# Rotary products summed before the transposes, and the order of work changed in two attention stages of a four-stage kernel

## Chip, cores and metric

One Trainium2 chip, one of its cores. The metric is the device time of one execution in microseconds (us); lower is better. Engines are called PE (TensorE, the matmul engine, with PEld for its weight loads), DVE (VectorE), ACT (ScalarE), POOL (GpSimd) and SP (SyncE, which issues most DMAs).

## What is computed

The input is 16 sequences of 256 tokens and 128 features. Four stages follow one another, each with a residual and a layer norm around it: a linear attention (a), a local transformer of two layers (b), a causal attention with 16 heads (c), and a mixture of 8 experts (d). The change touches b and c. Their core in the reference, cut to what matters:

```
# local transformer, each of 2 layers: 8 heads of 64, window 64
q = l2norm(q) * qs;  k = l2norm(k) * ksc
q = q * cos * scale + rotate_half(q) * sin * scale      # rotary
k = k * cos / scale + rotate_half(k) * sin / scale
sim = einsum('bhwid,bhwjd->bhwij', bq, bk)              # masked, softmax, times v, times wo
x = x + o @ wo                                          # then a feed-forward with gelu

# causal attention: 16 heads of 64, 256 tokens
a = softmax(where(causal, -inf, q k^T * scale));  y = (a v) @ w_o
```

## The kernel before, in words

Each engine has its own program, written out by hand; engines meet only at semaphores. Loops run over sequences, two per pass of a hardware loop.

**Local attention (`local_transformer`).** Per layer, `over_local` runs a start, then for each sequence `s` four slots `p` = 0 to 3, one per pair of heads, then a drain. `g` numbers the pairs. In a slot PE does `score(g)` (three groups of products into two banks of PSUM), `turn(g - 2)` (six transposes of normalised probabilities, banks 5 and 7), `weigh(g - 3)` (probabilities times values, bank 6), and, by slot, one more thing: in slots 0 and 2 `turn_rotated` for one of the two 128-token tiles of the next sequence, and `project` (q and k of a tile, banks 0 and 1); in slot 1 `project_o` (bank 7); in slot 3 `values` (banks 5 and 7). DVE takes the maxima of the scores, copies bank 7 out, makes `unit_k` and `rotate_q`; ACT does the exponentials, squares and roots, and copies bank 5 and 6 out; POOL makes `rotate_k` and multiplies the probabilities by the inverse sums (`normalise`). `rot_q[j]` and `rot_k[j]` each hold two 128x512 halves: the product with the cosine table in half 0, the product of the swapped input with the sine table in half 1. The two are added by PE: `turn_rotated` transposes both halves into the same place of PSUM, the second accumulating onto the first (L632), so 2 halves x 4 chunks for q and as many for k. `five` and `two` are the channels of banks 5 and 7: `ch.filling()` waits until what was last written to the bank has been read.

**Causal attention (`causal_attention`).** Eight slots per sequence, one per pair of heads. In each slot PE does `score(g)`, `project(g + 1)`, `weigh(g - 3)`, `turn_prob(g - 2)`. Work for the next sequence `s + 1` lies between: POOL's `sum_z` adds the two parts of the input (slot 0, ahead of `normalise`), PE's `turn_z` transposes it at the end of slot 0, DVE's `z_stats` and `z_normed` (slots 1 and 2) make `x2`, PE's `turn_x2` transposes it in the middle of slot 3, ACT's `high` and DVE's `low` split it in two parts, and PE's `values(s + 1, 0)` at the end of slot 3 needs them. Work for the sequence before: `project_o`, `residual`, `r_normed` make `x3`; PE's `turn_x3` at the end of slot 6, ACT's `take_x3` in slot 7, then PE's `values(s + 1, 3)` in the same bank (7, MISC), which waits for that, then `route`. POOL also stores the rows of `x3` and sends them off by indirect DMAs (`send` in slots 6 and 7, `store` in slot 7). `exponentials` is ACT's work on the scores, `normalise` POOL's on the probabilities.

Semaphores of the first stage are cleared by POOL at the start of the causal stage (`M.done_with`), since their numbers are used again there.

Of the kernel before, what the change touches and what calls it, by code (L numbers as in the profile page):

```python
# [10 lines left out]
ALU = mybir.AluOpType  # L11
# [93 lines left out]
def linear_attention(nc, M, dram):  # L105
# [4 lines left out]
    with ctx:  # L110
# [34 lines left out]
        M.done_with = [kv_made, q_made, kv_biased, k_silu, q_silu, halves, squares, q_norm2, k_norm2, norms, k_scaled, states, state_ready, out_made, o_var, o_rstd, o_normed, o_turned, o_fea_ready, f_made, r_var, r_rstd, x1_ready, x1_turned, x1_stored, biased, spare] + own_v + own_a  # L145
# [282 lines left out]
def local_transformer(nc, M, dram):  # L428

    ctx = ExitStack()  # L430
    with ctx:
# [41 lines left out]
        spare = sem("b_spare")  # L473
        c_w_steps = sem("b_c_w_steps")
# [58 lines left out]
        def _(pool):  # L533
            for s in (h_ready, k_rotated, normed):
                pool.sem_inc(s, C)
# [14 lines left out]
            def rotate_k(l, s, u, j):  # L550
                pool.wait_ge(k_unit_ready, C + tile(l, s, j) + 1)
                gate(pool, spare)
                nc.gpsimd.tensor_tensor(by_head(rot_k[j][:, 0, :]), by_head(k_unit[:, :]), table(l, 2, j), ALU.mult)  # L553
                for t in range(2):
                    nc.gpsimd.tensor_tensor(half_heads(rot_k[j][:, 1, :], t), half_heads(k_unit[:, :], 1 - t), table_half(l, 3, j, t), ALU.mult)
                nc.gpsimd.tensor_copy(q_scale[u][:, j, :], root[j][:, 0:LO_H]).then_inc(k_rotated, 1)
# [52 lines left out]
        def _(pe):  # L609
# [16 lines left out]
            def turn_rotated(l, s, j):  # L626
                for src, ch, b, sig, made in ((rot_q[j], five, 5, five_filled, q_rotated), (rot_k[j], two, 7, two_filled, k_rotated)):
                    pe.wait_ge(made, C + tile(l, s, j) + 1)
                    ch.filling()
                    for c in range(CH):  # L630
                        for w in range(2):
                            last = mm(bank(b)[:, c * P:(c + 1) * P], src[:, w, c * P:(c + 1) * P], M.ident[:, :], is_transpose=True,  # L632
                                      start=(w == 0), stop=(w == 1))
                    last.then_inc(sig, 1)
# [58 lines left out]
            def slot(l, s, u, p, at):  # L693
                n = l * SEQ + s
                g, c = n * PAIRS + p, u * PAIRS + p
                if p == 0:
                    five.at(five_before(l, s, at))
                    two.at(two_before(l, s, at))
                    turned[0], turned[1] = [None, five.uses - 1], [None, two.uses - 1]
                    behind = 1 if at == 0 else 2  # L700
                    pe.wait_ge(five_read, C + five.uses - behind)
                    pe.wait_ge(two_read, C + two.uses - behind)
                score(g, u, p)
                if exists(at, p, 2):
                    turn(g - 2, c - 2)
                if exists(at, p, 3):
                    if p == 3:
                        weigh(g - 3, u, 0, 0)
                    else:
                        weigh(g - 3, 1 - u, p + 1, 0)  # L710
                if p in (0, 2) and coming(at, 1):
                    turn_rotated(l, s + 1, p // 2)
                if p == 0 and coming(at, 1):
                    project(l, s + 1, 1 - u, 1)
                if p == 2 and coming(at, 2):
                    project(l, s + 2, u, 0)
                if p == 1 and exists(at, 0, 2 * PAIRS):
                    project_o(l, n - 2, u)
                if p == 3 and coming(at, 1):
                    values(l, s + 1, 1 - u)  # L720
# [168 lines left out]
        def _(dve):  # L889
# [16 lines left out]
            own_s, own_m, own_h = (Steps(dve, s, 1) for s in (own_squares, own_max, own_hn))  # L906
# [13 lines left out]
            def rotate_q(l, s, j):  # L920
                v.tensor_tensor(by_head(rot_q[j][:, 0, :]), by_head(bank(0)), table(l, 0, j), ALU.mult)
                for t in range(2):
                    last = v.tensor_tensor(half_heads(rot_q[j][:, 1, :], t), half_heads(bank(0), 1 - t), table_half(l, 1, j, t), ALU.mult)  # L923
                last.then_inc(q_rotated, 1)
# [43 lines left out]
            def slot(l, s, u, p, at):  # L968
# [11 lines left out]
                if ahead and not coming(at, ahead[0]):  # L980
                    ahead = None
                if ahead:
                    sums(l, s + ahead[0], ahead[1])
                if exists(at, p, 2):
                    take_turned(c - 2)
# [231 lines left out]
def causal_attention(nc, M, dram):  # L1217
# [3 lines left out]
    with ctx:  # L1221
# [38 lines left out]
        nothing = lambda *a: None  # L1260

# [16 lines left out]
        def _(pool):  # L1278
# [38 lines left out]
            def slot(s, u, p, first, last, older):  # L1317
                g = s * PAIRS + p
                if p == 0 and not last:
                    sum_z(s + 1)  # L1320
                normalise(g, p)
                if p == 3 and not last:
# [24 lines left out]
        def _(pe):  # L1347
# [117 lines left out]
            def slot(s, u, p, first, last, older):  # L1465
# [10 lines left out]
                if p == 3 and not last:  # L1476
                    turn_x2(s + 1, 1 - u)
# [12 lines left out]
                if p == 0 and not last:  # L1490
                    turn_z(s + 1, False)
                if p == 3 and not last:
# [33 lines left out]
        def _(act):  # L1526
# [54 lines left out]
            def slot(s, u, p, first, last, older):  # L1581
                g = s * PAIRS + p
                exponentials(g, p)
# [4 lines left out]
                if p == 3 and not last:  # L1588
                    high(s + 1, 1 - u)
                if p == 7 and not first:  # L1590
                    take_x3(s - 1)
# [852 lines left out]
```

## Time and profile before

| | us |
|---|---|
| median of 3 runs | 2268.21 |
| lowest and highest | 2266.06, 2271.18 |
| the profiled execution | 2268.99 |
| its span, first to last instruction | 2267.1 |

| part of the profiled execution | from, to (us) |
|---|---|
| linear attention (a) | 0 to 214 |
| local attention, layer 0 | 214 to 640 |
| feed-forward, layer 0 | 640 to 757 |
| local attention, layer 1 | 757 to 1169 |
| feed-forward, layer 1 | 1169 to 1277 |
| causal attention (c) | 1277 to 2037 |
| experts (d) | 2037 to 2267 |

In rows of instructions "L632" is line 632 of the kernel. In a timeline each row gives start, duration, engine, line, what is written from what, and how many instructions were merged (x8); in brackets stands how long the engine sat idle before, and whose work ended that. In a table of windows, PEclk is the clock of TensorE granted to it, as a share of its full 2.4 GHz.

### The profile page before, as it was taken

Reading aid. Unit: us, or ns where it says so; the run is one execution under the profiler, and the core shown is the slowest. Engines: PE = TensorE matmul, PEld = TensorE weight load, DVE = VectorE, ACT = ScalarE, POOL = GpSimd, SP = SyncE. Lnnn points to the kernel's source line nnn. Section 1 sums busy time; section 2 is a strip of 40 time slices with the busy share of each in tenths; the row PEclk is TensorE's granted clock in tenths of the full one; section 3 lists DMA queues with packets and bytes.
Section 4 is the critical chain, followed back from the end, with each engine's and each line's share of the span. In section 5 each row is a group of like instructions: output and inputs, shape, how many; then the busy total and the mean of one; then the engine's idle time right before and its main releaser. Section 6 shows DMA issues by size and latency. Waiting matters only on the chain. (4 is left out here: it accounts for less than half of the span.)

```text
span 2267.1 us, 43092 instructions
## 1 busy us (share of the span) xinstructions
PE 1838.2 (81%) x11614; PEld 1239.9 (55%) x11615; DVE 1298.8 (57%) x3761; ACT 1115.8 (49%) x3629; POOL 978.4 (43%) x1371
## 2 busy tenths in 40 slices
PE   4665788888889598888889688788887888879991
PEld 2543455555544355555553366566665666658881
DVE  4775566666633366666643346555555555576675
ACT  3443466655652266556553255454454444544444
POOL 0001344444410244444440186666566665664432
PEclk8776899999999799999999899999999999999995
DMA  3004993000000000000000200000000000002213
GB/s 109 28 19 60 122 120 40 0 0 0 1 5 0 11 1 0 0 0 0 0 1 0 79 1 3 10 5 6 5 7 9 5 6 5 8 13 60 55 54 117
DMA packets 67469, 54.84 MB, mean 24 GB/s; under 512 B 6656, under 2 KB 61312, under 8 KB 66816
## 3 DMA queue, kind: packets, MB, share of 16 engines
q1 hardware_dynamic: 62976, 44.38, 12.0%
q0 software_dynamic: 4352, 8.95, 1.2%
q8 instruction: 42, 0.69, 0.1%
q14 instruction: 99, 0.81, 0.1%
HBM read 42.28 MB, written 28.48 MB: 31 GB/s over the span
## 5 line engine op out<-in xcount | busy, mean ns | idle before, releaser
L553 POOL TENSOR_TENSOR b_rot<-b_k_unit,b_tables 128x512 f32<-128x512 f32 x64 | 81.6, 1274 | 380.7 <-DVE b_k_unit L918 241.5
L632 PE MATMUL banks<-ident,b_rot 128*128 128x128 f32 x1024 | 148.8, 293 | 64.0 <-DVE b_rot L923 37.4
L808 ACT ACTIVATE b_prob<-banks,b_neg,b_q_scale 128x128 f32<-128x128 f32 x256 | 115.8, 452 | 120.8 <-DVE b_neg L954 120.8
L632 PEld LDWEIGHTS banks<-ident,b_rot 128*128 128x128 f32 x1024 | 118.1, 149 | 95.4 <-issue 55.0
L1670 DVE TENSOR_REDUCE c_neg<-banks 128x1 f32<-128x128 f32 x256 | 72.4, 283 | 168.6 <-PE banks L1401 153.7
L1314 POOL TENSOR_SCALAR c_prob<-c_prob,c_inv_sum 128x128 f32<-128x128 f32 x128 | 77.3, 604 | 168.4 <-DVE c_inv_sum L1676 168.3
L1553 ACT ACTIVATE c_prob<-banks,c_neg 128x128 f32<-128x128 f32 x128 | 46.8, 366 | 204.4 <-DVE c_neg L1671 204.4
L623 PE MATMUL banks<-b_wqkv,b_h 128*128 x256 | 125.7, 615 | 15.4 <-POOL b_h L548 8.6
L810 ACT ACTIVATE b_prob<-banks,b_neg,b_q_scale 128x192 f32<-128x192 f32 x256 | 128.8, 503 | 0.0
L1681 DVE COPY c_prob_t<-banks 128x384 f32<-128x384 f32 x128 | 71.2, 556 | 92.1 <-PE banks L1411 87.1
L799 ACT ACTIVATE b_prob_t<-banks 128x384 f32<-128x384 f32 x128 | 62.7, 490 | 120.5 <-PE banks L660 120.2
L952 DVE TENSOR_REDUCE b_mx<-banks 128x2 f32<-128x256 f32 x128 | 53.7, 419 | 118.0 <-PE banks L652 118.0
L1424 PE MATMUL banks<-c_prob_t,c_v 128*64 128x256 f32 (+1 forms) x1024 | 117.9, 353 | 4.1 <-issue 3.8
L1315 POOL TENSOR_SCALAR c_prob<-c_prob,c_inv_sum 128x256 f32<-128x256 f32 x128 | 117.9, 921 | 0.0
L660 PE MATMUL banks<-ident,b_prob 128*128 128x128 f32 x768 | 112.2, 282 | 1.0 <-DVE xb L940 0.6
L672 PE MATMUL banks<-b_prob_t,b_v 128*64 128x256 f32 (+1 forms) x1024 | 111.5, 339 | 1.3 <-ACT b_o_fea L815 1.1
L2186 POOL DMA_INDIRECT expert_answers<-d_y,d_x_row x72 | 69.0, 958 | 100.6 <-ACT d_y L2003 98.2
L562 POOL TENSOR_TENSOR b_prob<-b_prob,b_inv_sum 128x256 f32<-128x256 f32 x128 | 78.5, 613 | 75.1 <-DVE b_inv_sum L944 68.4
L1671 DVE TENSOR_REDUCE c_neg<-banks 128x1 f32<-128x256 f32 x256 | 105.9, 414 | 0.0
L563 POOL TENSOR_TENSOR b_prob<-b_prob,b_inv_sum 128x384 f32<-128x384 f32 x128 | 105.9, 827 | 0.0
L780 ACT ACTIVATE b_sq<-banks 128x1024 f32<-128x1024 f32 x64 | 65.5, 1023 | 67.8 <-PE banks L623 67.8
L660 PEld LDWEIGHTS banks<-ident,b_prob 128*128 128x128 f32 x768 | 81.9, 141 | 30.1 <-issue 27.8
(354 smaller groups left out, 5374.5 us busy)
## 6 DMA issues: line engine op xcount, KB each, us to landing
expert_rows<-in_pad SPq DMA_DIRECT2D x8, 2064.0 KB, 47.2
d_x_row<-expert_rows SPq DMA_DIRECT2D x72, 64.5 KB, 1.9
d_w<-in_d_w SPq DMA_DIRECT2D x2, 2048.0 KB, 10.3
x_fea<-in_x_fea SPq DMA_DIRECT2D x16, 128.0 KB, 2.3
x_tok<-in_x SPq DMA_DIRECT2D x16, 128.0 KB, 2.3
out_x<-d_res SPq DMA_DIRECT2D x8, 256.0 KB, 2.3
b_wqkv<-in_b_wqkv SPq DMA_DIRECT2D x1, 1536.0 KB, 8.4
d_w<-in_c_w SPq DMA_DIRECT2D x1, 1536.0 KB, 11.8
```

The costliest lines, as they stand in the source:

```text
L553: nc.gpsimd.tensor_tensor(by_head(rot_k[j][:, 0, :]), by_head(k_unit[:, :]), table(l, 2, j), ALU.mult)
L562: nc.gpsimd.tensor_tensor(own[:, :, 0:P], own[:, :, 0:P], heads_wide(inv[:, :, 0], P), ALU.mult)
L563: nc.gpsimd.tensor_tensor(own[:, :, PW - S1:PW], own[:, :, PW - S1:PW], heads_wide(inv[:, :, 1], S1), ALU.mult).then_inc(normed, 1)
L623: last = mm(bank(part), h_fea[u][:, j * P:(j + 1) * P], M.b_wqkv[:, l, part * INNER:(part + 1) * INNER], start=True, stop=True)
L632: last = mm(bank(b)[:, c * P:(c + 1) * P], src[:, w, c * P:(c + 1) * P], M.ident[:, :], is_transpose=True, start=(w == 0), stop=(w == 1))
L660: last = nc.tensor.transpose(bank(b)[:, t * P:(t + 1) * P], prob[c % 4][:, k, t * P:(t + 1) * P], M.ident[:, :])
L672: last = mm(bank(6)[rows, j * P:TOK], v_tok[u][:, j, vc], prob_t[p % 2][k][:, j * TOK:j * P + TOK], start=(j == 0), stop=(j == TILES - 1))
L808: a(own_p[:, k, 0:P], bank(b)[:, 0:P], ACT.Exp, bias=own_n[:, k, 0:1], scale=q_scale[u][:, 0, 2 * p + k:2 * p + k + 1], accum_out=own_s[:, ...
L810: a(own_p[:, k, PW - S1:PW], bank(b)[:, P:P + S1], ACT.Exp, bias=own_n[:, k, 1:2], scale=q_scale[u][:, 1, 2 * p + k:2 * p + k + 1], accum_ ...
L1315: nc.gpsimd.tensor_scalar(own[:, P:PW], own[:, P:PW], inv_sum[p % 2][:, k, 1:2], None, ALU.mult).then_inc(S["normed"], 1)
L1424: last = mm(bank(OUT)[rows, j * P:TOK], v_tok[u][:, j, vc], prob_t[p % 2][k][:, j * TOK:j * P + TOK], start=(j == 0), stop=(j == TILES - 1))
L1671: v.tensor_reduce(neg[p % 2][k][:, 1:2], bank(b)[:, P:PW], AX, ALU.max, negate=True).then_inc(S["neg_ready"], 1)
```

## The change

In the local attention, DVE adds the two halves of `rot_q` and POOL those of `rot_k`, each into half 0, after a wait on the engine's own products (two new semaphores); PE then transposes half 0 alone. PE's `turn_rotated` comes after `project` in its slot, and DVE's `take_turned` ahead of `sums`. In the causal attention, POOL's `sum_z` is done four slots earlier (slot 4 of the sequence two before), PE's `turn_x2` at the end of slot 2, and ACT's `high` and `take_x3` ahead of the exponentials of their slot. Four more semaphores are cleared at the start of the causal stage.

```diff
-        M.done_with = [kv_made, ..., biased, spare] + own_v + own_a
+        M.done_with = [kv_made, ..., biased, spare] + own_v + own_a + x_fea_loaded + x_tok_loaded
...
+        k_parts, own_rotated = sem("b_k_parts"), sem("b_own_rotated")
...
                 for t in range(2):
-                    nc.gpsimd.tensor_tensor(half_heads(rot_k[j][:, 1, :], t), half_heads(k_unit[:, :], 1 - t), table_half(l, 3, j, t), ALU.mult)
-                nc.gpsimd.tensor_copy(q_scale[u][:, j, :], root[j][:, 0:LO_H]).then_inc(k_rotated, 1)
+                    last = nc.gpsimd.tensor_tensor(half_heads(rot_k[j][:, 1, :], t), half_heads(k_unit[:, :], 1 - t), table_half(l, 3, j, t), ALU.mult)
+                last.then_inc(k_parts, 1)
+                nc.gpsimd.tensor_copy(q_scale[u][:, j, :], root[j][:, 0:LO_H])
+                pool.wait_ge(k_parts, C + tile(l, s, j) + 1)
+                gate(pool, spare)
+                nc.gpsimd.tensor_tensor(rot_k[j][:, 0, :], rot_k[j][:, 0, :], rot_k[j][:, 1, :], ALU.add).then_inc(k_rotated, 1)
...
                     for c in range(CH):
-                        for w in range(2):
-                            last = mm(bank(b)[:, c * P:(c + 1) * P], src[:, w, c * P:(c + 1) * P], M.ident[:, :], is_transpose=True,
-                                      start=(w == 0), stop=(w == 1))
+                        last = nc.tensor.transpose(bank(b)[:, c * P:(c + 1) * P], src[:, 0, c * P:(c + 1) * P], M.ident[:, :])
...
-                if p in (0, 2) and coming(at, 1):
-                    turn_rotated(l, s + 1, p // 2)
                 if p == 0 and coming(at, 1):
                     project(l, s + 1, 1 - u, 1)
                 if p == 2 and coming(at, 2):
                     project(l, s + 2, u, 0)
+                if p in (0, 2) and coming(at, 1):
+                    turn_rotated(l, s + 1, p // 2)
...
                 v.tensor_tensor(by_head(rot_q[j][:, 0, :]), by_head(bank(0)), table(l, 0, j), ALU.mult)
+                own_r.at(tile(l, s, j))
                 for t in range(2):
                     last = v.tensor_tensor(half_heads(rot_q[j][:, 1, :], t), half_heads(bank(0), 1 - t), table_half(l, 1, j, t), ALU.mult)
-                last.then_inc(q_rotated, 1)
+                own_r.link(last)
+                v.tensor_tensor(rot_q[j][:, 0, :], rot_q[j][:, 0, :], rot_q[j][:, 1, :], ALU.add).then_inc(q_rotated, 1)
...
+                if exists(at, p, 2):
+                    take_turned(c - 2)
                 if ahead:
                     sums(l, s + ahead[0], ahead[1])
-                if exists(at, p, 2):
-                    take_turned(c - 2)
```

And in the causal attention (POOL, PE and ACT in turn):

```diff
+        nearly = lambda s: isinstance(s, int) and s >= SEQ - 2
...
-                if p == 0 and not last:
+                if p == 0 and first:
                     sum_z(s + 1)
                 normalise(g, p)
+                if p == 4 and not nearly(s):
+                    sum_z(s + 2)
...
-                if p == 3 and not last:
-                    turn_x2(s + 1, 1 - u)
...
                 if p == 0 and not last:
                     turn_z(s + 1, False)
+                if p == 2 and not last:
+                    turn_x2(s + 1, 1 - u)
...
+                if p == 3 and not last:
+                    high(s + 1, 1 - u)
+                if p == 7 and not first:
+                    take_x3(s - 1)
                 exponentials(g, p)
...
-                if p == 3 and not last:
-                    high(s + 1, 1 - u)
-                if p == 7 and not first:
-                    take_x3(s - 1)
```

## Rows read from the trace of the kernel before

**Rows 1.** Busy time: PE, PEld, DVE, ACT, POOL; then PEclk, DMA, GB/s

```profile
214.00:640.00 426.00, 361.54 (x2334) 228.44 (x2336) 255.13 (x574) 244.40 (x781) 189.33 (x287) 0.97 0.43 41
...
1277.00:2037.00 760.00, 637.81 (x4764) 461.65 (x4764) 431.90 (x1540) 368.63 (x1456) 486.36 (x677) 0.93 0.03 11
```

**Rows 2.** Waits of PE, local attention, 300 to 600: us, times, longest

```profile
PE banks L681 <- DVE b_prob_t L936: 17.6, 12, 1.5
PE banks L632 <- DVE b_prob_t L936: 11.1, 17, 0.8
PE banks L639 <- DVE b_prob_t L936: 5.6, 12, 0.5
```

**Rows 3.** Timeline of PE over one sequence of the local attention

```profile
451.85 0.43 PE L646 MATMUL banks<-masks 128*128 128x320 bf16 x2
...
456.15 1.99 PE L681 MATMUL banks<-b_o_fea,b_wo 128*128 128x256 f32 x8 [1.51 <-DVE b_prob_t L936]
457.98 0.43 PE L646 MATMUL banks<-masks 128*128 128x320 bf16 x2
...
462.88 1.09 PE L632 MATMUL banks<-ident,b_rot 128*128 128x128 f32 x8 [0.83 <-DVE b_prob_t L936]
463.81 1.88 PE L623 MATMUL banks<-b_wqkv,b_h 128*128 x4
465.53 0.44 PE L646 MATMUL banks<-masks 128*128 128x320 bf16 x2
...
470.81 0.43 PE L646 MATMUL banks<-masks 128*128 128x320 bf16 x2
...
477.30 0.44 PE L646 MATMUL banks<-masks 128*128 128x320 bf16 x2
```

**Rows 4.** Timeline of DVE in slots 1 and 2 of that sequence

```profile
454.19 1.22 DVE L911 TENSOR_REDUCE b_ss<-b_sq 128x16 f32<-128x1024 f32 x1
...
461.66 0.70 DVE L954 SCALAR_TENSOR_TENSOR b_neg<-b_mx,b_q_scale 128x4 f32<-128x4 f32 x1
```

**Rows 5.** Timeline of POOL in slot 2 of that sequence

```profile
459.69 1.27 POOL L553 TENSOR_TENSOR b_rot<-b_k_unit,b_tables 128x512 f32<-128x512 f32 x1 [6.62 <-DVE b_k_unit L918]
460.94 1.40 POOL L555 TENSOR_TENSOR b_rot<-b_k_unit,b_tables 128x256 f32<-128x256 f32 x2
```

**Rows 6.** Groups by line, whole span: busy us, mean ns; idle before

```profile
L2330 DVE TENSOR_TENSOR a_wkv<-a_wkv,ident 128x512 f32<-128x512 f32 x1 | 0.7, 691 | 8.4 <-DMA a_bo<-in_a_bo 8.4
```

**Rows 7.** Waits of PE, causal attention, 1350 to 1950 us

```profile
PE banks L1370 <- POOL c_z L1284: 52.4, 13, 4.3
PE banks L1353 <- ACT center L1569: 19.8, 13, 1.5
PE banks L1353 <- DVE c_x_lo L1659: 16.5, 13, 1.4
```

**Rows 8.** Timeline of PE, causal attention: slot 2; later turn_z and slot 1

```profile
1525.85 0.38 PE L1394 MATMUL banks<-masks 128*128 128x256 bf16 x2
...
1529.43 0.38 PE L1394 MATMUL banks<-masks 128*128 128x256 bf16 x2
...
1566.72 0.68 PE L1370 MATMUL banks<-ident,c_z 128*128 128x128 f32 x2 [4.18 <-POOL c_z L1284]
...
1573.48 0.38 PE L1394 MATMUL banks<-masks 128*128 128x256 bf16 x2
```

**Rows 9.** Busy time after that wait, columns as in rows 1

```profile
1566.60:1573.20 6.60, 6.48 (x30) 4.43 (x31) 2.96 (x13) 2.10 (x9) 2.82 (x4) 0.50 0.00 0
```

**Rows 10.** Timeline of POOL, causal attention, probabilities of slots 6 to 0

```profile
1552.48 0.60 POOL L1314 TENSOR_SCALAR b_w<-b_w,c_inv_sum 128x128 f32<-128x128 f32 x1 [0.95 <-DVE c_inv_sum L1676]
...
1565.74 0.74 POOL L1284 TENSOR_TENSOR c_z<-xb 128x256 f32 x1
...
1568.51 0.91 POOL L1315 TENSOR_SCALAR c_prob<-c_prob,c_inv_sum 128x256 f32<-128x256 f32 x1
```

**Rows 11.** Waits of DVE in the causal attention, 1350 to 1950 us

```profile
DVE c_neg L1670 <- issue: 14.9, 5, 3.0
```

More of the change, by code:

```diff
@@ L144, in linear_attention @@
         own_a = [sem(f"a_scalar_steps{k}") for k in range(3)]
-        M.done_with = [kv_made, q_made, kv_biased, k_silu, q_silu, halves, squares, q_norm2, k_norm2, norms, k_scaled, states, state_ready, out_made, o_var, o_rstd, o_normed, o_turned, o_fea_ready, f_made, r_var, r_rstd, x1_ready, x1_turned, x1_stored, biased, spare] + own_v + own_a
+        M.done_with = [kv_made, q_made, kv_biased, k_silu, q_silu, halves, squares, q_norm2, k_norm2, norms, k_scaled, states, state_ready, out_made, o_var, o_rstd, o_normed, o_turned, o_fea_ready, f_made, r_var, r_rstd, x1_ready, x1_turned, x1_stored, biased, spare] + own_v + own_a + x_fea_loaded + x_tok_loaded
         K0 = lambda u: 2 * u
@@ L533, in _ @@
         def _(pool):
-            for s in (h_ready, k_rotated, normed):
+            for s in (h_ready, k_rotated, k_parts, normed):
                 pool.sem_inc(s, C)
@@ L905, in _ @@
             two = Channel(dve, two_filled, two_read)
-            own_s, own_m, own_h = (Steps(dve, s, 1) for s in (own_squares, own_max, own_hn))
+            own_s, own_m, own_h, own_r = (Steps(dve, s, 1) for s in (own_squares, own_max, own_hn, own_rotated))
             def sums(l, s, j):
```

## The prediction

> **What bounds the kernel now.** I read first the busy times by stage, since the change touches two stages and the mean over the span would mix them. In the first local attention PE is busy for 361.5 of 426 us at a granted clock of 0.97, DVE for 255.1, ACT for 244.4 and POOL for 189.3; in the causal attention PE for 637.8 of 760 us at 0.93, POOL for 486.4 and DVE for 431.9 [rows 1]. No other engine comes near PE, so both stages go by PE's program and by the places where it stands still. Those are what the second view, PE's waits, shows. In 300 us of local attention, 12 sequences, it waits 17.6 us ahead of project_o, 11.1 us ahead of the k transposes and 5.6 us ahead of the values, each time for DVE's copy out of bank 7 [rows 2]. In 600 us of causal attention it waits 13 times for POOL's z, 52.4 us in all, 13 times for ACT's take_x3, 19.8 us, and 13 times for DVE's low part of x2, 16.5 us [rows 7]. The third view, the timelines, gives the length of each slot: the reader is to look at the starts of the mask products (L646 locally, L1394 in the causal stage), each of which opens a slot.
>
> **The change in the causal attention.** It adds no arithmetic there; it only moves steps.
>
> *sum_z.* PE's turn_z at the end of slot 0 waits 4.18 us [rows 8], because POOL gets to z last: probabilities, store and sends of slots 6 and 7 come first, and z is done from 1565.74 on, right ahead of the probabilities of slot 0 [rows 10]. Done four slots before, z is ready long ago. The 52.4 us go. The waits of the first two sequences I leave as they are: there POOL is behind with a cast of weights, and PE would meet the lack of probabilities instead.
>
> *The clock.* In the 6.6 us after that wait the granted clock is 0.50, that is 1.2 GHz [rows 9]; it fell after PE had stood still for 4.18 us, and not after the waits of 1.3 to 1.5 us of rows 7. From turn_z to the end of slot 1 PE takes 1573.48 - 1566.72 = 6.76 us [rows 8]. At full clock a slot of the same work takes 1529.43 - 1525.85 = 3.58 us [rows 8], and the two transposes some 0.23 (eight of this shape take 463.81 - 462.88 = 0.93 us [rows 3]). So a stretch at half clock costs 6.76 - 3.81 = 2.95 us. How many there are: a mean of 0.93 over 760 us [rows 1] is 0.14 x 760 = 106 us at half; some 30 of those I put down to the start and the weight cast, which leaves 76 / 6.7 = 11 stretches, and 11 x 2.95 = 33 us. They go if no wait of that length is left.
>
> *take_x3.* It moves ahead of exponentials which themselves wait for the maxima, so it costs ACT nothing, and PE's values(s + 1, 3) finds the bank read. 13 x 1.52 us in the window, 20 us in all.
>
> *turn_x2 and high.* x2 is ready about when PE ends slot 2, so turn_x2 there will wait some 0.25 us (from where z_normed ends; an estimate), but ACT and DVE then have the whole of slot 3. Of 16.5 / 13 = 1.27 us I take 1.0 as won, over 15 sequences less one: 14 us. Were both waits to stay it would be 0, with no wait at all 19.
>
> *What is late next.* Two things. DVE loses up to 3.0 us before the first maxima after its loop's branch, 14.9 us in 5 times, put down to issue [rows 11]; some 0.9 of each is ordinary, and half of the rest is now covered by the long wait. PE's next score would have to wait some 1.0 us for it, 6 or 7 times: 6 us. And POOL: from the probabilities of slot 6 to those of slot 0 it has work from 1552.48 to 1569.42 [rows 10], less z 16.2 us, in which there is one short pause. PE, with its waits gone, asks for the last of these in slot 2: three slots later, of 3.58 us at least [rows 8] and with transposes and values more in slots 7 and 0, and some 2.9 us into the slot. That is 13.6 us at least and by my estimate 15.5, so POOL is just in time or just late; I take off 0.5 us per sequence, 6 us. Ends: 0 and 25.
>
> Sum for this stage: 52 + 33 + 20 + 14 - 6 - 6 = 107 us.
>
> **The change in the local attention.** A sequence now takes 477.30 - 451.85 = 25.45 us, in slots 1, 2, 3 and 0 of 6.13, 7.55, 5.28 and 6.49 us [rows 3].
>
> *Removed:* per tile 8 of 16 transposes, 0.93 us, twice per sequence, 1.9 us, all on PE.
>
> *Added:* per tile one sum on DVE and one on POOL. DVE's own nearest row is a sum of two 128x512 arrays of SBUF, 0.69 us [rows 6]; spaced one after the other some 0.6. POOL's product of 128x512 took 1.27 us [rows 5], and its sum of the same size and two inputs I take at that. Neither engine lacks time (DVE 255 + 20 of 426, POOL 189 + 41); what counts is who waits. Queued behind DVE's sum are the maxima of the slot, and behind them ACT's exponentials; behind POOL's sum its probabilities of the slot before. PE's project now waits for q_rotated and is ahead of the transposes.
>
> *The two engines in each other's way.* POOL works on rot_k while DVE makes rot_q. DVE's small product b_neg, which reads two arrays of SBUF, has four elements per partition and yet took 0.70 us, and ended just as POOL's products did [rows 4, 5]. The new sum reads two arrays of SBUF, and is issued about when POOL goes from its first to its second product. I bound its wait by 0 and by the 1.40 us of both later products [rows 5], and take 0.7 us or less, half of that, after which POOL is the one to wait. The Trainium skill, page SBUF — State Buffer, section "Who interferes with whom", says that a DVE instruction with two SBUF inputs contends with a GpSimd one that reads SBUF, and that the later of the two blocks until the other has finished; by that rule, the 0.70 us of b_neg agrees, and the sum would cost the full rest of POOL's product each time (rival 1).
>
> *Slot 1.* take_turned comes ahead of the reduction of 1.22 us [rows 4], so the wait of 1.51 us ahead of project_o [rows 3] shrinks to about 0.15: slot 4.75 us. ACT's roots come 0.5 us later, under PE's work.
> *Slot 2.* Some 2.8 us of scores, turns and weights (slot 0's 6.49 us less project's 465.53 - 463.81 = 1.72 and 16 transposes), then project waits until q_rotated, about 3.3 to 4.7 us after the slot's start, takes 1.72, and 8 transposes 0.93; the k sum is done about 6.2 us after it. With POOL held up once by DVE's sum the slot is 6.85 us, against 7.55. Ends: 6.3 and 7.6.
> *Slot 3.* The wait of 5.6 / 12 = 0.47 us [rows 2] goes: 4.8 us.
> *Slot 0.* PE had no wait here. The maxima start one sum later, b_neg can be held by POOL's new sum for up to 1.27 us, the exponentials end later, and bank 5 is read only after them, so that the next slot's turns come late. 7.4 us with this carried over, against 6.49. Ends: 6.7 and 7.7.
> Together 23.8 us, a gain of 1.6; I take 1.5. Ends 2.4 and 0.4, from the ends of the slots with some of each.
>
> Over 2 x 15 sequences 45 us. The starts of the two layers, where each tile goes through DVE and POOL with PE waiting, lose 1 us each: 43 us. DVE's and POOL's semaphores, and the four more clears ahead of a wait for a DMA, cost nothing that shows.
>
> **Sum.** 107 + 43 = 150 us from the profiled execution's 2268.99 us (a span of 2267.1 and 1.9 around it, 0.8 above the median): 2119 us.
>
> **Rivals.**
> 1. *The shared path of DVE and POOL eats the local gain.* Each DVE sum waits out both of POOL's products (1.4 us), each b_neg POOL's sum. Slots 2 and 0 then last 7.6 and 7.7, and with the gains of slots 1 and 3 the sequence falls by 0.4 us or less: 0 to 12 us locally instead of 43, time 2155. For it: the length of b_neg. Against: the sum is issued near the end of a POOL product. Chance 0.2.
> 2. *POOL becomes the bound of the causal stage.* If its 16.2 us come too late by 2 us per sequence, and PE stands long enough for the clock to fall again, the stage wins only the waits less 12 x 2, and no clock: 52 + 20 + 14 - 30 = 56 us, time 2268.99 - 56 - 43 = 2170. For it: how closely the numbers meet. Chance 0.12.
> 3. *More than forecast:* local slots at their better ends (2.4 us per sequence, 70 us) and no loss to POOL or to DVE's branch (119): 2080. Chance 0.13.
> 4. *Slower.* The rotation slots become a chain: DVE's sum behind POOL's two products, b_neg behind POOL's sum, exponentials behind both, and PE's project, moved ahead, stands behind the first. At 1.4 + 1.27 + 0.6 us twice per sequence, with none of it under PE's work, this is 6.5 us less the 1.9 of transposes and the 1.8 of waits in slots 1 and 3: 2.8 us per sequence, 84 us. It decides only if the causal stage wins less than 84, as in rival 2 with POOL later by 4 us: then some 2290. Chance 0.02.
>
> **How the numbers follow.** The forecast's chance is 0.53. The range has to reach into rivals 1, 2 and 3: 2080 to 2178 us. Below it lie the better halves of rival 3, above it rival 4 and the worse part of rival 2, less than 2 in 10 together. About 0.2% (4.5 us) is what a measurement of this kernel can tell from no change. All cases but the last are faster by far more than that: faster 0.96, same 0.01, slower 0.03.
>
> **What would show it.** In the causal stage of the changed kernel: no wait of turn_z for z, none of values for take_x3, a granted clock near 1.00 where it is 0.93, sequences of some 38.5 us; POOL's busy share near 0.8. If waits of the transposes for POOL's probabilities stand there with 2 us or more per sequence, rival 2 holds. In the local stage: transposes down to 8 per tile, 12 x 0.15 us left ahead of project_o, PE waiting ahead of L623 for DVE's sum instead; the sum's own duration tells rival 1 (0.69 us alone, over 1.3 when held), and sequences of 23.9 us. The forecast is wrong if the local sequence stays above 25 us, or if the clock in the causal stage still falls once per sequence.

## The result and the profile after

The changed kernel takes 2142.11 us (2139.93 to 2143.85, 4 runs) against 2268.05 us (2266.06 to 2271.18): a ratio of 0.9438, 95% interval 0.9425 to 0.9452. The forecast was 2119, the range 2080 to 2178. The profiled execution took 2143.31 us, its span is 2141.3. Medians of before differ by a few microseconds between chips (2268 to 2272), so the runs below are compared by their ratios to it.

By stage, read from PE's first and last products of each (before, after):

| | before | after | gain | forecast |
|---|---|---|---|---|
| local attention, layer 0 | 432.4 | 422.5 | 9.9 | |
| local attention, layer 1 | 432.2 | 421.9 | 10.3 | |
| both layers | | | 20.2 | 43 |
| causal, first sequence to last | 689.1 | 583.9 | 105.2 | 107 |

So the causal half came as forecast, and the local half brought less than half of its sum. Busy time by stage, columns as in [rows 1] (the last stretch is the steady part of the causal attention):

```profile
214.00:640.00 426.00, 350.40 (x2120) 209.56 (x2121) 300.38 (x608) 240.39 (x785) 244.12 (x318) 0.95 0.38 42
...
1330.00:1880.00 550.00, 531.82 (x4233) 389.59 (x4231) 385.68 (x1355) 322.39 (x1285) 422.06 (x604) 1.00 0.02 8
```

In the causal stretch the granted clock is 1.00 (0.93 over the stage before, [rows 1]), PE is busy for 531.8 of 550 us and POOL for 422.1, 77%. PE's waits there, which answer to [rows 7]:

```profile
PE banks L1402 <- DVE c_qk L1672: 7.4, 5, 1.7
PE banks L1384 <- DVE c_x L1653: 4.5, 12, 0.6
...
PE banks L1419 <- POOL c_prob L1321: 0.8, 4, 0.2
```

Waits for z, for take_x3 and for the low part of x2 are gone. PE's turn_x2 (L1384) meets x2 0.4 us too early each time, POOL's probabilities are late by 0.8 us in 550 us, and the score waits five times for DVE's copy of q and k (L1672), which is late each time DVE has gone through its loop's branch. A sequence takes 39.0 us, before 47.3.

In the local attention PE's waits from 300 to 600 us, which answer to [rows 2]:

```profile
PE banks L628 <- DVE b_rot L929: 14.8, 25, 1.0
PE banks L663 <- ACT b_v L798: 12.2, 13, 1.0
PE banks L663 <- ACT b_q_fea L794: 6.5, 13, 0.5
PE banks L636 <- POOL b_rot L561: 4.5, 12, 0.4
```

Before, PE waited 34 us in this stretch for DVE's copy out of bank 7 [rows 2]. Those waits are gone, and 38 us of new ones stand there: project (L628) for DVE's sum, the turns (L663) for ACT's copies out of bank 5, the k transposes (L636) for POOL's sum. One sequence in PE's timeline, which answers to [rows 3]:

```profile
454.41 0.43 PE L649 MATMUL banks<-masks 128*128 128x320 bf16 x2
...
458.05 1.98 PE L628 MATMUL banks<-b_wqkv,b_h 128*128 x4 [0.85 <-DVE b_rot L929]
...
460.84 0.65 PE L636 MATMUL banks<-ident,b_rot 128*128 128x128 f32 x4 [0.37 <-POOL b_rot L561]
461.33 0.43 PE L649 MATMUL banks<-masks 128*128 128x320 bf16 x2
```

Slot 2 is 461.33 - 454.41 = 6.92 us long. As means over nine sequences in mid-layer, slots 1, 2, 3 and 0 take 5.13, 6.92, 4.54 and 7.32 us, 23.9 together; the forecast had 4.75, 6.85, 4.8 and 7.4, 23.8. Ten sequences in mid-layer took 255.1 us before and take 239.1 now. DVE and POOL in slot 0 and in slot 2 (DVE's two rows of slot 0, then one of slot 2; POOL's likewise):

```profile
445.09 1.01 DVE L929 TENSOR_TENSOR b_rot<-b_rot 128x512 f32<-128x512 f32 x1
...
446.93 1.22 DVE L959 SCALAR_TENSOR_TENSOR b_neg<-b_mx,b_q_scale 128x4 f32<-128x4 f32 x1
...
457.30 0.69 DVE L929 TENSOR_TENSOR b_rot<-b_rot 128x512 f32<-128x512 f32 x1
```

```profile
444.82 1.86 POOL L556 TENSOR_TENSOR b_rot<-b_k_unit,b_tables 128x256 f32<-128x256 f32 x2
...
446.87 1.26 POOL L561 TENSOR_TENSOR b_rot<-b_rot 128x512 f32<-128x512 f32 x1
...
457.36 1.90 POOL L556 TENSOR_TENSOR b_rot<-b_k_unit,b_tables 128x256 f32<-128x256 f32 x2
```

POOL's two products together take 1.86 and 1.90 us where they took 1.40 [rows 5], both times beside DVE's sum. In slot 2 the sum starts 0.06 us ahead of the products and takes 0.69 us, no longer than the free one of [rows 6]; in slot 0 it is issued 0.27 us behind the first product and takes 1.01, and the second product waits in its turn. In slot 0 b_neg, issued 0.06 us after POOL's sum, ends with it: 1.22 us for four elements per partition. The rule that the prediction took from the Trainium skill, page SBUF — State Buffer, section "Who interferes with whom", fits the trace here.

Then the start of a layer, from the first project to the first score. Before:

```profile
214.92 3.55 PE L623 MATMUL banks<-b_wqkv,b_h 128*128 x4 [8.59 <-POOL b_h L548]
223.86 3.74 PE L632 MATMUL banks<-ident,b_rot 128*128 128x128 f32 x16 [5.39 <-DVE b_rot L923]
227.40 2.36 PE L623 MATMUL banks<-b_wqkv,b_h 128*128 x4
234.89 3.72 PE L632 MATMUL banks<-ident,b_rot 128*128 128x128 f32 x16 [5.13 <-DVE b_rot L923]
...
242.06 0.44 PE L646 MATMUL banks<-masks 128*128 128x320 bf16 x2
```

and after:

```profile
214.22 3.78 PE L628 MATMUL banks<-b_wqkv,b_h 128*128 x4 [8.32 <-POOL b_h L549]
224.21 1.11 PE L636 MATMUL banks<-ident,b_rot 128*128 128x128 f32 x4 [6.22 <-DVE b_rot L929]
226.92 1.11 PE L636 MATMUL banks<-ident,b_rot 128*128 128x128 f32 x4 [1.60 <-POOL b_rot L561]
227.83 3.62 PE L628 MATMUL banks<-b_wqkv,b_h 128*128 x4
237.40 1.11 PE L636 MATMUL banks<-ident,b_rot 128*128 128x128 f32 x4 [5.95 <-DVE b_rot L929]
240.10 1.11 PE L636 MATMUL banks<-ident,b_rot 128*128 128x128 f32 x4 [1.59 <-POOL b_rot L561]
241.01 3.62 PE L642 MATMUL banks<-b_wqkv,b_h 128*128 x4
...
246.62 0.43 PE L649 MATMUL banks<-masks 128*128 128x320 bf16 x2
```

27.1 us became 32.4 (in layer 1 26.9 became 32.0). The waits for DVE are 0.8 us longer, a second one of 1.6 us for POOL stands in each tile, and the projects after them run at half clock to their end: 3.62 us, where 2.36 were enough before.

### The profile page after: what moved, and what is told of

It is laid out like the page before. It is cut to its first block and busy times, and to the rows that moved or that the text cites. A ratio compares the mean times of both kernels' runs of the same rounds, so it can differ in the third digit from the quotient of the medians.

```text
span 2141.3 us, 42285 instructions
## 1 busy us (share of the span) xinstructions
PE 1771.8 (83%) x11102; PEld 1175.2 (55%) x11103; DVE 1394.7 (65%) x3825; ACT 1103.0 (52%) x3629; POOL 1088.6 (51%) x1435
## 5 line engine op out<-in xcount | busy, mean ns | idle before, releaser
L628 PE MATMUL banks<-b_wqkv,b_h 128*128 x256 | 140.8, 677 | 59.4 <-DVE b_rot L929 44.5
L663 PE MATMUL banks<-ident,b_prob 128*128 128x128 f32 x768 | 113.8, 284 | 42.0 <-ACT b_v L798 26.4
L636 PE MATMUL banks<-ident,b_rot 128*128 128x128 f32 x512 | 86.1, 296 | 48.2 <-DVE b_rot L929 25.8
L663 PEld LDWEIGHTS banks<-ident,b_prob 128*128 128x128 f32 x768 | 83.1, 142 | 75.8 <-ACT b_v L798 34.6
L556 POOL TENSOR_TENSOR b_rot<-b_k_unit,b_tables 128x256 f32<-128x256 f32 x128 | 119.8, 956 | 0.0
L636 PEld LDWEIGHTS banks<-ident,b_rot 128*128 128x128 f32 x512 | 63.2, 150 | 101.9 <-issue 91.9
L1432 PE MATMUL banks<-c_prob_t,c_v 128*64 128x256 f32 (+1 forms) x1024 | 111.5, 338 | 4.1 <-issue 3.0
L628 PEld LDWEIGHTS banks<-b_wqkv,b_h 128*128 128x128 f32 x256 | 48.2, 209 | 112.6 <-DVE b_rot L929 58.9
L933 DVE COPY b_k_fea<-banks 128x512 f32<-128x512 f32 x64 | 44.3, 692 | 98.2 <-PE banks L636 98.2
```

The costliest lines, as they stand in the source:

```text
L556: last = nc.gpsimd.tensor_tensor(half_heads(rot_k[j][:, 1, :], t), half_heads(k_unit[:, :], 1 - t), table_half(l, 3, j, t), ALU.mult)
L628: last = mm(bank(part), h_fea[u][:, j * P:(j + 1) * P], M.b_wqkv[:, l, part * INNER:(part + 1) * INNER], start=True, stop=True)
L636: last = nc.tensor.transpose(bank(b)[:, c * P:(c + 1) * P], src[:, 0, c * P:(c + 1) * P], M.ident[:, :])
L663: last = nc.tensor.transpose(bank(b)[:, t * P:(t + 1) * P], prob[c % 4][:, k, t * P:(t + 1) * P], M.ident[:, :])
L1432: last = mm(bank(OUT)[rows, j * P:TOK], v_tok[u][:, j, vc], prob_t[p % 2][k][:, j * TOK:j * P + TOK], start=(j == 0), stop=(j == TILES - 1))
```

## Experiments

All kernels were timed beside the kernel before. "Sequence" is the mean of ten sequences in mid-layer of the local attention, from the starts of the mask products, and in the causal attention that of nine.

| run | local | causal | time | ratio to before (95%) |
|---|---|---|---|---|
| before | 25.5 | 47.3 | 2268 to 2272 | 1 |
| after | 23.9 | 39.0 | 2142.11 | 0.9438 (0.9425 to 0.9452) |
| c_only | 25.5 | 39.1 | 2163.31 | 0.9529 (0.9511 to 0.9548) |
| b_only | 23.9 | 47.4 | 2252.65 | 0.9916 (0.9896 to 0.9936) |
| z_only | 25.5 | 41.8 | 2202.08 | 0.9700 (0.9684 to 0.9717) |
| x_moves | 25.5 | 44.4 | 2234.82 | 0.9853 (0.9838 to 0.9868) |
| busy_wait | 25.5 | 45.1 | 2249.16 | 0.9903 (0.9887 to 0.9920) |
| no_sums | 23.3 | 39.2 | 2106.46 | 0.9269 (0.9252 to 0.9286) |
| q_sum | 23.6 | 39.3 | 2129.17 | 0.9385 (0.9371 to 0.9400) |
| k_sum | 22.8 | 39.2 | 2101.90 | 0.9270 (0.9254 to 0.9287) |
| start_plain | 24.0 | 39.2 | 2132.49 | 0.9411 (0.9391 to 0.9432) |
| pe_order | 28.8 | 39.0 | 2279.74 | 1.0036 (1.0025 to 1.0047) |
| sums_first | 25.0 | 39.0 | 2169.69 | 0.9554 (0.9537 to 0.9571) |
| k_sum_start | 22.8 | 39.0 | 2093.13 | 0.9215 (0.9200 to 0.9231) |

### The two halves alone

c_only is the kernel before with all of the causal moves, b_only with all of the local change.

> Only the moves in the causal attention; the local attention is as before. By the stages of the two traces the causal stage fell by 105 us (first mask product to last: 689.1 to 583.9 us) and everything else by 21. Theory (the stages do not act on each other): 2268 - 105 = 2163 us, within 3. Rival (part of the causal gain comes from what the local attention leaves behind, clock or queues): over 2170 or under 2155.

> Only the local attention's change, the causal attention as before. Theory: 2 x 10 us less, 2247 us, in which the 10 whole sequences in the middle of each layer give 16.0 us and the edges of the layer (start, first three and last sequences) take 6 back. Rival (the moves are independent only in the trace): under 2240 or over 2255.

The halves win 4.7% and 0.8%, together 5.5% of the 5.6% measured, so within the intervals they don't touch each other. c_only confirms the causal sum; b_only shows that the local shortfall is made in the local stage itself, with the same slot lengths as in the changed kernel.

### Inside the causal half

z_only: POOL's sum_z four slots earlier, nothing else.

```diff
-                if p == 0 and not last:
+                if p == 0 and first:
                     sum_z(s + 1)
                 normalise(g, p)
+                if p == 4 and not nearly(s):
+                    sum_z(s + 2)
```

> In the causal attention, of the moves only sum_z is done four slots earlier; turn_x2, high and take_x3 stay, the local attention as before. Theory: the waits for z (52 us) and the half-clock stretches after them (33 us) go, less 6 to 10 us for DVE's branch, which gets exposed: 2268 - 77 = 2191 us, a granted clock of 1.00 in the middle of the stage. Rival (the clock falls without that wait too): some 30 us more, 2221 us.

x_moves: the rest of the causal moves (turn_x2 at the end of slot 2, high and take_x3 ahead of the exponentials), with z late as before.

> The kernel before with the other causal moves alone: PE's turn_x2 at the end of slot 2, ACT's high and take_x3 ahead of the exponentials of their slot; POOL's sum_z stays in slot 0, the local stage is as before. Additive theory: 13 x 1.52 us of waits for take_x3 and some 1.0 us for x2 in 14 sequences go, 20 + 14 us, while the 4.2 us wait for z and the half clock after it stay: sequences of 44.9 us (47.26 before), time 2269 - 34 = 2235. Rival, not additive: POOL's chain from the probabilities of slot 6 to those of slot 0 sets the period as long as z is in it, so what the two waits give back comes up again as a longer wait for z: sequences of 46 to 47 us, a wait for z of over 5 us, time 2250 to 2265.

busy_wait: the kernel before, with 28 transposes of the identity into bank 7 ahead of the wait for z, so that PE works while it waits.

```diff
-                pe.wait_ge(S["z_ready"], C + s + 1)
...
+                    for k in range(28):
+                        nc.tensor.transpose(bank(MISC)[:, 0:P], M.ident[:, :], M.ident[:, :])
+                pe.wait_ge(S["z_ready"], C + s + 1)
```

> The kernel before, but ahead of its wait for z PE transposes the identity 28 times into the bank that turn_z is about to fill (28 x 0.116 = 3.2 us of work nobody needs, within the wait of 4.2 us). z comes as late as before. Theory (the clock falls because PE stands still, and costs 2.95 us each of 11 to 12 times): clock 1.00 in the middle of the stage and 2268 - 33 = 2235 us. Rival 1 (the slow stretch costs nothing, other engines would take as long): 2268 us with the clock at 1.00. Rival 2 (transposes do not hold the clock up): it still falls, 2268 us or more.

PE's waits from 1350 us on, first z_only (to 1900), then x_moves (to 1950):

```profile
PE banks L1356 <- DVE c_x_lo L1662: 18.9, 14, 1.4
...
PE banks L1427 <- issue: 5.2, 13, 0.4
```

```profile
PE banks L1371 <- POOL c_z L1285: 60.3, 13, 5.2
```

From the first to the last sequence z_only takes 68.0 us less and x_moves 37.1, and together they would be 105.1, what the changed kernel won. So x_moves came as its additive theory said (2234.82 against 2235), though the wait for z grew from 4.0 to 4.6 us on average: slot 0 takes back 6.9 us over the 15 sequences, and slot 1, with shorter stretches at half clock, gives 7.1. That the two add up to the changed kernel so closely is in part luck: slot by slot they don't. Slots 0 and 3 win 41.8 and 19.6 us in z_only and x_moves together and 48.7 and 24.1 in the changed kernel, slot 1 wins 34.1 and there 25.6.

z_only won less than forecast (68 of 52 + 33 = 85, less the 6 for DVE's branch: 79). Two things took the rest: slot 0 is longer by 1.4 to 1.8 us in the five sequences in which DVE comes late after its branch, 8.1 us where 6 was taken off, and slot 3 is longer by 6.2 us in all. busy_wait shows the second too. The stretch after its idle transposes (the first of the 28 stands in the row before), then PE's next two waits in slot 3:

```profile
1519.82 3.11 PE L1369 MATMUL banks<-ident 128*128 128x128 f32 x27
1524.06 0.44 PE L1372 MATMUL banks<-ident,c_z 128*128 128x128 f32 x2 [1.13 <-POOL c_z L1284]
...
1527.89 0.38 PE L1396 MATMUL banks<-masks 128*128 128x256 bf16 x2
...
1534.03 0.87 PE L1426 MATMUL banks<-c_prob_t,c_v 128*64 128x256 f32 x8 [0.43 <-issue]
...
1537.29 0.50 PE L1353 MATMUL banks<-c_w_lo,c_x_hi 128*128 128x512 f32 x1 [1.36 <-DVE c_x_lo L1661]
```

```profile
1350.00:1950.00 600.00, 541.67 (x4359) 406.89 (x4358) 353.16 (x1271) 306.30 (x1221) 398.14 (x568) 1.00 0.02 6
```

The granted clock is 1.00 over the 600 us, and from turn_z to the end of slot 1 PE takes 1527.89 - 1524.06 = 3.83 us, as the prediction had reckoned (3.81) against 6.76 at half clock [rows 8]. Yet the kernel gains only 21 us by the medians and 16.8 in the trace from the first sequence to the last, not 33. The trace says where the rest went. Slot 1 gives 27.0 us, in the 12 sequences that had run at half clock there, and slot 0 of the same sequences 3.7. Against that stand 8.6 us in slot 0 of the first three sequences, where PE had waited for z for 0, 0 and 1.8 us, so that the idle transposes lengthen them; and slot 3, which grows from 6.1 to 6.6 us, 5.6 in all. Of its 0.5 us, 0.4 is a new wait ahead of weigh (L1426), and only 0.1 a longer one for the low part of x2: PE, faster in slot 1, comes to both earlier. The profile names no releaser for the first; DVE's copy of the turned probabilities, which weigh reads, ends 0.2 us before it. The clock's worth was thus nearly right (some 30 us gross), and a part of it is given back at the next waits.

The Trainium skill, page TensorE: Matmul & The Clock Gate, Part 4 (PE-mode transpose), says that transposes don't engage the full clock, as they don't count as work of PE in the same way. By that rule the clock would have fallen in busy_wait as before. The run speaks against it: with nothing but fp32 transposes in the wait the clock stayed at 1.00.

### The sums, a table of two by two

no_sums keeps only the new local orders and lets PE add both pairs of halves; q_sum keeps DVE's sum for q, k_sum POOL's for k. The diff of k_sum against the changed kernel; that of q_sum is its mirror image on POOL, no_sums has both:

```diff
-                        last = nc.tensor.transpose(bank(b)[:, c * P:(c + 1) * P], src[:, 0, c * P:(c + 1) * P], M.ident[:, :])
+                        parts = 2 if src is rot_q[j] else 1
+                        for w in range(parts):
+                            last = mm(bank(b)[:, c * P:(c + 1) * P], src[:, w, c * P:(c + 1) * P], M.ident[:, :], is_transpose=True,
+                                      start=(w == 0), stop=(w == parts - 1))
...
-                own_r.link(last)
-                v.tensor_tensor(rot_q[j][:, 0, :], rot_q[j][:, 0, :], rot_q[j][:, 1, :], ALU.add).then_inc(q_rotated, 1)
+                last.then_inc(q_rotated, 1)
```

> The changed kernel, but rot_k's halves are added by PE again (16 instead of 8 transposes for q and k, 12 in all per tile), and POOL makes no sum; DVE's sum for rot_q stays. Theory that the POOL sum holds DVE's b_neg and so the exponentials: b_neg after the rotation falls from a mean of 0.64 to about 0.3 us, slot 0 is shorter, and at the starts of the layers PE no longer waits 1.27 us twice for POOL's sum: sequences of 23.9 us or less in spite of 0.93 us more of transposes, starts some 2.5 us shorter, time 2135 to 2142. Rival, that PE's work alone counts: 30 x 0.93 us = 28 us slower, 2170.

> The changed kernel, but rot_q's halves are added by PE again and DVE makes no sum; POOL's sum for rot_k stays. Theory that DVE's sum is what PE's project waits for and what holds POOL's products: POOL's products of 128x256 fall from 0.96 to about 0.73 us, PE's wait for q_rotated ahead of project goes (14.8 us in 12 sequences), slots 2 and 0 keep their length although 8 transposes come back: sequences within 0.4 us of 23.9, time 2135 to 2150. Rival, that PE's work alone counts: 30 x 0.93 us = 28 us slower, 2170. Against q_sum this tells which of the two sums is worth what.

> The changed kernel without either sum: PE adds both pairs of halves again (16 transposes per tile), only the local orders are new (project ahead of the turns, take_turned ahead of sums), the causal stage as changed. With the changed kernel (23.9 us per sequence), q_sum (23.6) and k_sum (22.8) this closes a two by two table. Theory that the two sums only cost, and that each cost is its own: 23.6 + 22.8 - 23.9 = 22.5 us per sequence, the starts of the layers shorter too, time 2085 to 2095. Rival, that POOL's sum for k is worth the 8 transposes that it saves on PE, since it holds nobody while DVE makes no sum: 22.8 + 0.93 = 23.7 us, time 2125 to 2135. In between: about even, 2100 to 2110.

| sequence, us | q's halves added by PE | q's halves added by DVE |
|---|---|---|
| k's halves added by PE | 23.3 (no_sums) | 23.6 (q_sum) |
| k's halves added by POOL | 22.8 (k_sum) | 23.9 (after) |

k_sum, with eight transposes per sequence more on PE than the changed kernel, is 1.1 us per sequence faster and 1.8% in all. That is far from what I expected (within 0.4 us of 23.9, 2135 to 2150 us). Its waits of PE and its products on POOL, from 300 to 600 us:

```profile
PE banks L666 <- ACT b_v L801: 11.6, 12, 1.0
...
PE banks L638 <- POOL b_rot L561: 4.1, 13, 1.9
```

```profile
L556 POOL TENSOR_TENSOR b_rot<-b_k_unit,b_tables 128x256 f32<-128x256 f32 x50 | 35.2, 726 | 0.0
```

PE hardly waits ahead of project any more (14.8 us in the changed kernel), nor for bank 5 with q in it (6.5), and POOL's products are back at 726 ns. The same line of the changed kernel, then b_neg's there and in k_sum:

```profile
L556 POOL TENSOR_TENSOR b_rot<-b_k_unit,b_tables 128x256 f32<-128x256 f32 x50 | 46.9, 958 | 0.0
```

```profile
L959 DVE SCALAR_TENSOR_TENSOR b_neg<-b_mx,b_q_scale 128x4 f32<-128x4 f32 x50 | 32.0, 640 | 1.7
```

```profile
L960 DVE SCALAR_TENSOR_TENSOR b_neg<-b_mx,b_q_scale 128x4 f32<-128x4 f32 x53 | 24.4, 461 | 1.8
```

b_neg took 305 ns before. Without POOL's sum (q_sum) it takes 442, without any sum (no_sums) 464, and in k_sum, with POOL's sum, 461. So POOL's sum alone does not hold it up; both sums together do. In slot 0 b_neg takes 0.31 us in no_sums and in k_sum, 0.47 in q_sum, and 1.22 in the changed kernel. The new order accounts for nearly half of the growth: in slots 1 and 3 b_neg took 0.16 us before and takes 0.42 to 0.44 in all four kernels of the table. It is PE's order that does it, since in pe_order these two are back at 0.16 us. My expectation of 0.3 us for q_sum missed that, and its 2129.17 us lies below the 2135 to 2142 expected.

no_sums takes 2.2 us off the sequence, more than the changed kernel (1.6): the local gain is one of order. In time too: c_only has the same causal half and the old local stage, and no_sums is 2.7% faster than that (0.9269 against 0.9529), the changed kernel 1.0%. POOL's sum pays 0.5 us per sequence on its own, about half of the transposes it saves. DVE's sum never pays: it costs 0.3 us beside no sum of POOL's, 1.1 beside one. The two costs are not additive, as they would be if each sum only lengthened its own engine's work. The rows fit a mutual hold of DVE and POOL (the sum between POOL's products, b_neg behind POOL's sum), with PE's project and k transposes behind it. Of the 0.8 us by which the two costs don't add up, 0.4 stand in slot 0, where b_neg is held, and 0.2 each in slots 1 and 2; that b_neg causes the first is read from the traces and not shown by a run. Whether the k sum pays in total is open. The ratios are the same (0.9270 and 0.9269). In the traces k_sum's layers are shorter by 2.6 and 2.5 us, as their starts lose 3.3 and 3.1 of what the sequences win.

### The starts of the layers

start_plain is the changed kernel, but the tiles of each layer's first sequence are rotated as before the change. k_sum_start is the same with q's halves always added by PE.

> The changed kernel, but the two tiles that each layer starts with are rotated as before: no sums, both halves turned by PE. All later tiles as in the changed kernel. Theory that the start of a layer lost its 5.2 us to the sums (each tile goes through DVE and POOL with PE waiting): first scores 28 instead of 32.4 us after the first project, 2 x 4.4 us, less half clock afterwards, time 2133. Rival, that the order of project and turns and not the sums costs the start: then nothing or at most 1 us per layer comes back, 2140 to 2142.

> Both findings together: q's halves are always added by PE, k's by POOL, save in the two tiles that each layer starts with, where PE adds both. Theory, additive: k_sum's 2101.9 less what the k sums alone cost at the two starts; start_plain won 9.6 us with both sums gone there, q_sum's and k_sum's starts say about half of it belongs to the k sum, so 2097. Rival: the start is bound by DVE's chain then, nothing comes back, 2102.

The start of layer 0 in k_sum_start:

```profile
214.59 3.47 PE L634 MATMUL banks<-b_wqkv,b_h 128*128 x4 [8.85 <-POOL b_h L552]
...
241.63 0.43 PE L658 MATMUL banks<-masks 128*128 128x320 bf16 x2
```

27.0 us again. start_plain came to 2132.49 (forecast 2133; by the ratios 6 us less than the changed kernel, 10 by the medians): its first score stands 26.4 us after the first project, and the first three sequences take 73.7 us instead of 75.8. So the sums, not the order, cost the starts; by the times alone the case would be weak, as the intervals of start_plain and of the changed kernel overlap, and starts that nobody changed last 26.2 to 28.5 us in the other traces. With one sum the start of layer 0 takes 29.3 us (q_sum) and 30.3 (k_sum), so the two add up. k_sum_start is the fastest kernel of all, 7.8% below before and 2.4% below the changed kernel; against k_sum the start is worth 0.6%, more than the 5 us expected.

### The orders

pe_order puts turn_rotated ahead of project again, sums_first DVE's reduction ahead of its copy out of bank 7 again; all else as in the changed kernel.

> The changed kernel with PE's turn_rotated ahead of project again; both sums stay. Theory that the sums make this order necessary: the turns wait for DVE's and POOL's sums with nothing between, so project comes up to 2 us later, some 1 to 2 us per slot of two, sequences of 26 to 27.5 us, time 2205 to 2250. Rival, that the order does not matter, since project waits for DVE's sum in either: 23.9 us, 2142.

> The changed kernel with DVE's reduction of 1.2 us ahead of its copy out of bank 7 again, as before the change. Theory: the waits ahead of project_o (1.4 us) and ahead of values (0.5 us) come back once per sequence each, sequences of 25.5 to 25.8 us, time 2142 + 30 x 1.7 = 2193. Rival, that the slots are now bound by DVE's and ACT's chains and hide it: within 10 us of 2142.

PE's waits in pe_order from 300 to 600 us, and the granted clock there:

```profile
PE banks L636 <- POOL b_rot L561: 20.6, 10, 2.1
PE banks L636 <- DVE b_prob_t L941: 17.9, 10, 1.8
PE banks L636 <- DVE b_rot L929: 14.1, 21, 1.0
```

```profile
300.00:600.00 300.00, 237.07 (x1378) 140.74 (x1376) 189.74 (x397) 158.76 (x506) 158.37 (x207) 0.91 0.17 19
```

With the sums and the old order a sequence takes 28.8 us, and the whole kernel is 0.4% slower than before although its causal half wins 105 us. Each rotation slot is then a chain (sum, transposes, project) with nothing in it to cover the waits, and the clock falls besides, to 0.91 over the stretch. It went past my range of 26 to 27.5, which had no term for the clock. sums_first brings back the waits ahead of project_o and values:

```profile
PE banks L684 <- DVE b_prob_t L941: 14.2, 12, 1.2
...
PE banks L642 <- DVE b_prob_t L941: 7.2, 12, 0.6
```

That is 1.8 us per sequence, but it only costs 1.0 (2169.69 us against the 2193 expected), as slot 0 is shorter by 1.1 (6.24 us): the wait for bank 5 with v in it goes. So about half of what slots 1 and 3 win by DVE's new order is paid back in slot 0.

## Why the prediction was right in one half and too high in the other

**Bounds, and the causal half.** That PE and its waits set the end of both stages holds in every run. For the causal stage 107 us was forecast and 105.2 measured; the waits for z, take_x3 and x2 went, and the clock stays at 1.00. Inside the sum, errors of 3 to 6 us cancel. Over the 15 sequences from first to last, slots 0 and 1 win 48.7 and 25.6 us, 74.3 together; forecast for z, the clock and DVE's branch were 52 + 33 - 6 = 79. Slots 2 and 3, where turn_x2 and high moved, win 10.5 (forecast 14), slot 7 with take_x3 20.3 (20). *The clock*, 33 us, was nearly right: there were 12 stretches and not 11, but of 2.5 us and not 2.95 (2.25 in slot 1 and 0.24 in turn_z), since in those slots the granted clock was between 0.51 and 0.70 and not 0.50 each time; that is 30 us. *DVE's branch*, 6 us, was too small: slot 0 is 1.5 to 1.9 us longer in the five sequences where DVE comes late, 8.2 us, and the first sequence loses 2.8 more in slots 0 and 1. *POOL late*, 6 us, was too large: it is late by 0.8 us in 550, though its busy share of 0.77 was forecast (0.8). So the total of 107 is closer than its terms were, and that part is luck.

**The local sequence.** 23.8 us forecast, 23.9 measured, with no slot off by more than 0.4 us. Project behind the sum, the vanished wait ahead of project_o, b_neg held up to 1.22 us (ends 0 and 1.27) and the 0.7 us or less for DVE's sum stand in the trace as named. Slot 1 missed by 0.38: I had priced the bank-5 lateness in slot 0 and left out the 0.50 us ahead of slot 1's turns.

**The term that failed.** "Over 2 x 15 sequences 45 us. The starts of the two layers ... lose 1 us each: 43 us." Measured is 20.2. The 1.6 us per sequence holds for ten of sixteen sequences, 2 x 16.0 = 32 us. The start of each layer loses 5.2 us, not 1: that is 10.4. The first three sequences win nothing (75.7 and 75.8 us), and the two sequences after the ten together lose 0.7 us per layer: 1.4. 32 - 10.4 - 0.2 - 1.4 = 20.0. At the starts it is the sums' own time (0.8 + 1.6 us per tile) and the clock, which the term left out; through the first sequences the clock stays low, as the windows of 245 to 322 us show, before and then after:

```profile
245.00:322.00 77.00, 64.82 (x418) 41.00 (x419) 49.54 (x112) 45.90 (x150) 37.97 (x58) 0.96 1.31 121
```

```profile
245.00:322.00 77.00, 61.34 (x348) 35.51 (x347) 56.36 (x110) 42.34 (x137) 44.44 (x58) 0.91 1.27 134
```

At the end of the layer no project is left to put ahead of the turns, and they stand for the sums with nothing between, at half clock after that:

```profile
601.26 0.65 PE L636 MATMUL banks<-ident,b_rot 128*128 128x128 f32 x4 [0.73 <-DVE b_rot L929]
603.97 1.11 PE L636 MATMUL banks<-ident,b_rot 128*128 128x128 f32 x4 [2.06 <-POOL b_rot L561]
```

That the sums cost the starts is shown by start_plain and k_sum_start; that they cost the end is read from the trace alone, as no run left them out only there.

**The rivals.** Rival 1 named the right place but too high a price: DVE's sum waits at most for the rest of one product, never for both, and POOL is the one that waits, 0.5 us. Still DVE's sum is a net loss, which the prediction didn't see because it compared the whole local change with the kernel before, and not its parts with one another. It set the 1.9 us of saved transposes beside the waits; the orders made the gain. Rival 2 did not come up. Rival 4's chain is real, pe_order shows it (3.3 us per sequence slower than before, the fallen clock included; 2.8 were reckoned), but the moved project covers it. Left open: how the 2.2 us of no_sums divide between PE's order and DVE's, since both were undone only with the sums in place.

## What to carry over

- Multiply a gain per iteration only by the iterations in which its cover exists. The first and last ones, where an engine has nothing else to do while it waits, pay the full length of the added step, and the clock after it.
- Work taken off the busiest engine is worth what its waits leave of it. Split such a change by engine and try each part: here one of two mirror-image sums paid a little and the other lost 1.1 us per sequence.
- When a long wait goes, look up the next ones that the same engine meets (here 0.5 us in slot 3, and DVE's late start after its branch in slot 0): a part of the gain turns up there unless they are moved as well.

## What the runs showed of the hardware

- Idle fp32 transposes in a wait of 4 us held TensorE's clock at 1.00 where it had fallen to 0.50 (busy_wait). Where there is no such wait they only cost their time: 8.6 us in three sequences.
- POOL's products wait for a DVE sum of two SBUF inputs that comes beside them (from 727 to 958 ns each on average), and a DVE instruction of four elements per partition that was issued 0.06 us behind a POOL sum took as long as that sum (1.22 us).
- DVE loses up to 3.4 us ahead of the first maxima after its loop's branch, five times (15.9 us) in 550 us, where before it was up to 3.0 [rows 11]. Before, PE's wait for z hid it, and no wait of the score for DVE stands among PE's; now it is the largest wait of PE in the causal stage (7.4 us in 5 times).
